# Low-rank factors and first weight tiles of the second stage prepared in the first, terms spread, launch order changed

### What is the reference?

```python
# stage A: x = layernorm(x + A(x))
approx_up = x @ up_w.T                       # 128 wide
delta = x @ gate_w.T - local_point
approx_out = approx_up @ local_approx_output.T
for m in 1..6:                               # Taylor terms
    dterm = exp(log|delta| * m - discount_factor[m-1])   # signed for odd m; 0 beyond 2.5 for m > 4
    approx_out += (dterm * approx_up) @ fuse_weight[:, :, m-1].T
A = approx_out + (silu(x @ ffn_gate_w.T) * (x @ ffn_up_w.T)) @ ffn_down_w.T      # hidden 1248
# stage B: x = layernorm(x + B(x)), hidden 1376, low rank 16
lin(x, w, a, b) = x @ w.T + 2.0 * (x @ a.T) @ b.T
B = lin(silu(lin(x, w1, A1, B1)) * lin(x, w3, A3, B3), w2, A2, B2)
# stage C: x = layernorm(x + mamba2_scan(x)); stage D: x = layernorm(x + ternary_ffn(x))
```

### What was edited?

Stage A gets buffers that live on into B (`Front`): raw and split weight tiles, the low-rank factors `left` and `right`, and `a2`. The factors are loaded in seven chunks through a buffer of A and split beside A's tiles. Near A's end the first two weight tiles of B are loaded, folded and split. The second half's norm moves from A's end into B's first pass, in steps (`early`, `late_turns`). In A the first half of x is transposed and its Taylor projections made before the second half is transposed; their weights are loaded ahead of the second half of x, and their low part moves from VectorE to GpSimd. The split of the fuse weights moves to ScalarE (high) and into tiles 0 to 2 on VectorE (low). The Taylor terms on GpSimd are spread over five tiles. In C, in the last unit of a group, one matmul pair (`seg(u, 1)`) goes behind `in_g(u, 0)`.

```diff
+    def chunks(self):
+        w = self.RW // 4
+        beside = ((0, 2), (0, 5), (0, 8), (1, 2))
+        right = [("right", self.right, slice(w * i, w * (i + 1)), slice(64, 96), beside[i]) for i in range(4)]
+        m = 2 * D + B_PAD // 2
+        return right + [("left", self.left, slice(0, 2 * D), slice(32, 64), (1, 5)),
+                        ("left", self.left, slice(2 * D, m), slice(32, 64), (1, 8)),
+                        ("left", self.left, slice(m, self.LW), slice(32, 64), (1, 9))]
...
-        early = HalfNorm(sh, ctx, f"{kind}_in", 1) if kind == "D" else None
+        early = HalfNorm(sh, ctx, f"{kind}_in", 1) if kind != "A" else None
...
             if kind == "A":
                 sp.dma_start(sh.ident[:, :], sh.ident_dram).then_inc(x0_in[0], 16)
                 sp.dma_start(sh.x[:, 0:HT, :], A["x"][:, 0:HT, :]).then_inc(x0_in[0], 16)
+                sp.dma_start(tay_raw[:, :], A["tay"]).then_inc(tay_in, 16)
                 sp.dma_start(sh.x[:, HT:TT, :], A["x"][:, HT:TT, :]).then_inc(x0_in[1], 16)
-                sp.dma_start(tay_raw[:, :], A["tay"]).then_inc(tay_in, 16)
...
             if kind == "B":
-                sp.dma_start(left_raw[:, :], extra["left"]).then_inc(left_in, 16)
-                sp.dma_start(right_raw[:, :], extra["right"]).then_inc(right_in, 16)
-                for n in range(TL):
...
+                for n in range(2, TL):
...
+            def load_front():
+                for n in range(2):
+                    sp.wait_ge(free13, 2 * TL - 1 + n)
+                    sp.dma_start(raw13[:, n, :], A["B13"][n, :, :]).then_inc(front.raw13_in[n], 16)
+                    sp.wait_ge(free2, 2 * TL - 1 + n)
+                    sp.dma_start(raw2[:, n, :], A["B2"][n, :, :]).then_inc(front.raw2_in[n], 16)
...
+        TERMS = (((), (1, 2), (3,), (4,), (5,), (6,)), ((1, 2), (3,), (4,), (5,), (6,), ()))
...
+            def front_tiles():
+                for n in range(2):
+                    fold13(n, n)
+                    v.wait_ge(fold_done, 2 * n + 2)
+                    v.wait_ge(up_mm, 2 * TL - 1 + n)
+                    v.tensor_scalar(w13h[:, n, :], raw13[:, n, :], 1.0, None, ALU.mult).then_inc(front.w13_hi, 1)
+                for n in range(2):
+                    fold2(n, n)
+                v.wait_ge(fold2_done, 1)
+                v.wait_ge(down_mm, 2 * TL - 1)
+                v.tensor_scalar(w2h[:, 0, :], raw2[:, 0, :], 1.0, None, ALU.mult).then_inc(front.w2_hi, 1)
...
-                v.tensor_copy(fuse_h[:, :, :], fuse_raw[:, :, :]).then_inc(tay_hi, 1)
-                v.wait_ge(tay_hi, 2)
-                v.tensor_tensor(fuse_l[:, :, :], fuse_raw[:, :, :], f32(fuse_h[:, :, :]), ALU.subtract)\
-                 .then_inc(tay_ready, 1)
...
+                    if kind == "A" and hf == 0 and isinstance(n, int) and n < 3:
+                        v.wait_ge(tay_hi, 2)
+                        for m in ((0, 1, 2), (3, 4), (5, 6))[n]:
+                            v.tensor_tensor(fuse_l[:, m, :], fuse_raw[:, m, :], f32(fuse_h[:, m, :]), ALU.subtract)\
+                             .then_inc(fuse_ready, 1)
...
+            if kind == "A":
+                front_tiles()
             half_sum(1)
+            if kind == "A":
+                return
...
-                    if kind == "A" and isinstance(n, int) and n < 2:
...
-                        for m in (range(1, 4), range(4, ORDERS + 1))[n]:
+                        for m in TERMS[hf][n]:
...
             if kind == "A":
-                for hf in range(2):
-                    pe.wait_ge(x0_in[0], 32)
...
+                x0_turn(0)
                 pe.wait_ge(x0_ready, KT)
                 pe.wait_ge(tay_ready, 1)
-            if kind == "B":
-                pe.wait_ge(packed, 3)
-                fold_up(0, 0)
-                fold_up(1, 1)
-                pe.wait_ge(packed, 5)
-                fold_down(0, 0)
-                fold_down(1, 1)
-                pe.wait_ge(fold2_done, 2)
...
+                    if hf == 0:
+                        x0_turn(1)
...
-                    if turns:
+                    if turns and late:
+                        pe.wait_ge(fold2_done, n + 2)
+                        for k in (2 * n - 8, 2 * n - 7):
+                            nm.turn(pe, k, turn_bank(hf, n, k))
+                    if turns and not late:
                         pe.wait_ge(nm.x_ready, 2 * n - 6)
                     if folds and not (isinstance(n, int) and n + 2 >= TL):
                         fold_up(n + 2, par)
+                    if turns and late:
+                        pe.wait_ge(nm.x_ready, 2 * n - 6)
...
                     for m in range(ORDERS + 1):
+                        if hf and m == 3:
+                            pe.wait_ge(packed, 5)
+                            pe.wait_ge(hid_done, 2 * TL)
+                            fold_up(0, 0)
+                            fold_up(1, 1)
...
+                    if hf:
+                        fold_down(0, 0)
+                        fold_down(1, 1)
                 down(hf, TL - 1, (TL - 1) % 2, False, True)
-            if kind != "D":
+            if kind == "B":
                 for k in range(KT):
                     norms[1].turn(pe, k, sh.bank[k])
...
                 if not u.first:
                     seg(u, 0)
+                    if not u.group_ended:
+                        seg(u, 1)
+                in_g(u, 0)
+                if u.group_ended:
                     seg(u, 1)
-                in_g(u, 0)
                 in_g(u, 1)
```

More of the change, by code:

```diff
@@ L115, in __init__ @@
         self.ahead = None
+        self.front = None
         self.x = ctx.enter_context(nc.sbuf_tensor("x_tokens", [P, TT, D], F32))
@@ L223, in __init__, with sem @@
         self.above_done, self.w13_ready = sem("above_done"), sem("w13_ready")
+class Front:
+    LW, RW = 2 * D + B_PAD, 2 * B_PAD + D
+    def __init__(self, nc):
+        self.ctx = ExitStack()
+        sb = lambda n, shape, dt=F32: self.ctx.enter_context(nc.sbuf_tensor(f"front_{n}", shape, dt))
+        self.semaphores = []
+        def sem(name):
+            self.semaphores.append(nc.alloc_semaphore(name=f"front_{name}"))
+            return self.semaphores[-1]
+        self.raw13, self.raw2 = sb("raw13", [P, 2, 2 * D]), sb("raw2", [P, 2, D])
+        self.w13h, self.w13l = sb("w13h", [P, 2, 2 * D], F32R), sb("w13l", [P, 2, 2 * D], F32R)
+        self.w2h, self.w2l = sb("w2h", [P, 2, D], F32R), sb("w2l", [P, 2, D], F32R)
+        with nc.sbuf_tensor("front_points", [P, 5 * HALF], F32) as points:
+            self.points = points
+        self.left = sb("left", [LORA_ROWS, 5 * HALF], F32R)
+        self.right = sb("right", [LORA_ROWS, self.RW], F32R)
+        self.a2 = sb("a2", [LORA_ROWS, P], F32R)
+        self.raw13_in, self.raw2_in = [sem(f"raw13_in{i}") for i in range(2)], [sem(f"raw2_in{i}") for i in range(2)]
+        self.w13_hi, self.w13_ready = sem("w13_hi"), sem("w13_ready")
+        self.w2_hi, self.w2_ready = sem("w2_hi"), sem("w2_ready")
+        self.lora_in, self.packed_hi, self.packed = sem("lora_in"), sem("packed_hi"), sem("packed")
+        self.fold_mm, self.fold_done = sem("fold_mm"), sem("fold_done")
+        self.fold2_mm, self.fold2_done = sem("fold2_mm"), sem("fold2_done")
+        self.a2_copied = sem("a2_copied")
+    def chunks(self):
[6 more added lines that the diff above has]
+                        ("left", self.left, slice(m, self.LW), slice(32, 64), (1, 9))]
+    PACKED = 7
 def feed_forward(nc, sh, kind, w13_dram, w2_dram, tiles, extra, out_dram=None):
@@ L231, in feed_forward @@
     ahead = sh.ahead
+    if kind == "A":
+        sh.front = Front(nc)
+    front = sh.front
     with Stage(nc) as ctx:
@@ L239, in feed_forward @@
         norms = [HalfNorm(sh, ctx, f"{kind}{hf}", hf) for hf in range(2)]
-        early = HalfNorm(sh, ctx, f"{kind}_in", 1) if kind == "D" else None
+        early = HalfNorm(sh, ctx, f"{kind}_in", 1) if kind != "A" else None
         in_pass = (early, norms[0])
-        if kind == "B":
[L244 to L250, removed]
-        if kind != "D":
[L252 to L255, removed]
+        if kind == "D":
+            raw13, raw2, w13h = ahead.raw13, ahead.raw2, ahead.w13h
+            w2h, w13l, w2l = sb("w2h", [P, 2, D], F32R), None, None
+        else:
+            raw13, raw2 = front.raw13, front.raw2
+            w13h, w13l, w2h, w2l = front.w13h, front.w13l, front.w2h, front.w2l
+        if kind == "B":
+            raw13_rest = sb("raw13", [P, TL - 2, 2 * D])
+            raw2_rest = sb("raw2", [P, TL - 2, D])
         gated = sb("gated", [P, 2, HALF])
@@ L264, in feed_forward @@
             extra_in, above_done = ahead.extra_in, ahead.above_done
+            w2_ready = sem("w2_ready")
+        elif kind == "B":
+            ctx.used_semaphores.extend(front.semaphores)
+            raw13_in, raw2_in = front.raw13_in, front.raw2_in
```

(152 more changed lines are left out.)

62 lines of the change are left out of this document (23 added, 39 removed).

### Where does the old version spend its time?

How to read it: one execution, slowest core, us unless ns; L and a number is a source line. 1 busy time by engine, 2 the same in 40 slices (tenths; PEclk the granted TensorE clock), 3 DMA queues, 4 the chain that set the end, 5 groups by cost and what they waited for, 6 DMA issues and landing times. The chain is left out here.

```text
span 2258.3 us, 35600 instructions
## 1 busy us (share of the span) xinstructions
PE 2120.7 (94%) x10769; PEld 1698.0 (75%) x10833; DVE 1728.2 (77%) x2942; ACT 1231.6 (55%) x2207; POOL 690.5 (31%) x418
## 2 busy tenths in 40 slices
PE   7999589978989999999999999999999999988997
PEld 6787478867867777777777777777777777766876
DVE  6444355547868889888888888888888888888886
ACT  2112113434357676776767767777776776763232
POOL 5544044421113324323333332333333323331000
PEclk9999789989999999999999999999999999998999
DMA  4211241313232212221221221221222122112433
GB/s 159 98 43 61 85 137 57 112 55 80 94 108 76 66 62 68 70 66 56 66 80 48 75 80 47 75 80 47 64 76 62 56 80 66 56 52 80 140 126 112
DMA packets 126019, 176.39 MB, mean 78 GB/s; under 512 B 17669, under 2 KB 83717, under 8 KB 125317
## 3 DMA queue, kind: packets, MB, share of 16 engines
q1 hardware_dynamic: 125892, 175.07, 24.7%
HBM read 165.72 MB, written 9.31 MB: 78 GB/s over the span
## 5 line engine op out<-in xcount | busy, mean ns | idle before, releaser
L72 PE MATMUL bank<-xT_hi,C_w_hi 128*128 128x512 f32 x1160 | 477.6, 412 | 16.0 <-POOL C_w_lo L1522 9.1
L73 PE MATMUL bank<-xT_lo,C_w_hi 128*128 128x512 f32 x1160 | 463.6, 400 | 0.0
L74 PE MATMUL bank<-xT_hi,C_w_lo 128*128 128x512 f32 x1160 | 463.2, 399 | 0.0
L1522 POOL TENSOR_TENSOR C_w_lo<-C_raw,C_w_hi 128x512 fp32r<-128x512 f32 x130 | 184.3, 1418 | 779.6 <-ACT C_w_hi L1616 734.2
L1229 DVE SCALAR_TENSOR_TENSOR C_acc<-bank,C_par,C_acc 128x510 f32<-128x510 f32 (+2 forms) x384 | 281.2, 745 | 53.2 <-ACT C_acc L1576 30.5
L1345 DVE TENSOR_TENSOR C_decay<-C_decay,C_cb 128x512 f32<-128x512 f32 x384 | 291.1, 786 | 4.8 <-ACT C_decay L1702 4.8
L72 PEld LDWEIGHTS bank<-xT_hi,C_w_hi 128*128 128x128 f32 x1160 | 223.1, 192 | 71.2 <-POOL C_w_lo L1522 10.4
L74 PEld LDWEIGHTS bank<-xT_hi,C_w_lo 128*128 128x128 f32 x1160 | 222.4, 192 | 52.4
L73 PEld LDWEIGHTS bank<-xT_lo,C_w_hi 128*128 128x128 f32 x1160 | 223.6, 193 | 46.0
L1326 DVE TENSOR_TENSOR C_group_out<-bank,C_group_out 128x512 f32<-128x512 f32 x184 | 126.4, 687 | 111.4 <-PE bank L74 111.4
L72 PE MATMUL bank<-C_out_hi,C_yg_hi 128*128 128x512 f32 x512 | 201.4, 393 | 7.3 <-DVE C_yg_lo L1315 4.9
(11 more groups left out here) (263 smaller groups left out, 4416.8 us busy)
## 6 DMA issues: line engine op xcount, KB each, us to landing
C_raw<-in_Cxg SPq DMA_DIRECT2D x65, 512.0 KB, 3.6
C_cs_second<-cs_rows SPq DMA_DIRECT2D x64, 512.0 KB, 4.6
C_raw_out<-in_Cout SPq DMA_DIRECT2D x64, 256.0 KB, 2.9
ahead_raw<-in_D SPq DMA_DIRECT2D x32, 512.0 KB, 3.6
A_raw<-in_A SPq DMA_DIRECT2D x20, 512.0 KB, 3.6
B_right_raw<-in_D SPq DMA_DIRECT2D x16, 512.0 KB, 3.6
ahead_raw<-in_D SPq DMA_DIRECT2D x32, 256.0 KB, 2.6
cb_rows<-C_decay SPq DMA_DIRECT2D x8, 768.0 KB, 3.2
```

The costliest lines, as they stand in the source:

```text
L72: pe.matmul(out, lh, rh, start=start, stop=False)
L73: pe.matmul(out, lh, rl, start=False, stop=False)
L74: return pe.matmul(out, ll, rh, start=False, stop=stop)
L1522: e.tensor_tensor(w_lo[:, slot, :], raw_at, f32(w_hi[:, slot, :]), ALU.subtract).then_inc(lo_done, 1)
```

### What were the times without the change?

| | |
|---|---|
| measured, median of 3 | 2260.9 us |
| profiled execution's own time | 2260.12 us |
| its span | 2258.3 us |
| TensorE busy (PE) | 2120.7 us, 94% |
| VectorE busy (DVE) | 1728.2 us, 77% |
| ScalarE busy (ACT) | 1231.6 us, 55% |
| GpSimd busy (POOL) | 690.5 us, 31% |

### Faster or slower?

The edit saved 3.0% of the run time.

The changed kernel takes 2191.93 us (median of 4 runs, 2191.04 to 2192.98) against 2258.67 us before in the same comparison: ratio 0.9704, 95% interval 0.9684 to 0.9723. That is 66.7 us less, where 41 us less were forecast. The profiled execution took 2191.96 us, with a span of 2189.8 us.

A forecast was written before the change was run, and what follows sets the result against it. TensorE was taken to set the time in the first two stages, with gains where it stands still. Terms of -23, -9, about -4 and -5 made -41: 2260.9 - 41 = 2220; predicted 2219 us, between 2208 and 2232.

The forecast's parts named there:

- The third stage: Third stage: seven waits for C_ms, 9.1 us, covered by gate matmuls, but that half's decays start later; counted as -5 us.
- The terms: First stage: spreading the Taylor terms on GpSimd removes two waits for A_w13l, 8.1 us, and clock dips behind them; -9 us.
- The seam between the first two stages: 260 to 300 us: 25.2 us idle and 7 us of half-clock work go, less late turns and fold; net -23 us.
- The start: First stage: launching Taylor products before the second half of x hides about 4 of 6.2 us waiting for xT_lo.
- The way to a slower kernel: Extra GpSimd and VectorE steps stretch each of 20 first-stage tiles by 2.5 us, 50 against 41: 2270 us; chance slower 0.02.

### Why the prediction had the direction and missed the size

The forecast was 2219 us, between 2208 and 2232, and the kernel took 2191.93: 66.7 us were gained where 41 were forecast. The direction and every place were right; all four terms were too small.

**The main cause.** The change takes away places where TensorE stood still, and each such place cost more than its wait, because TensorE's granted clock often fell to half behind it. The span lost 68.5 us. About 51 of them are idle time of TensorE (128.7 us before, 78.1 after), and about 18 are the same matmuls done faster (busy 2129.6 us before, 2111.7 after; the figures before are corrected for 64 matmuls that their trace lacks). The mean granted clock rose from 0.968 to 0.983. The forecast had about 38 of idle time (25.2, 8.1, 4 and 5 at the four places, less 4) and 4.5 by the clock, so it missed about 13 on each. That half clock costs time beside the wait was shown by filling a wait, and not removing it, with six useless matmuls at each of seven group ends in the third stage: the kernel became 7.7 us faster, with the clock at 1.00 behind all seven, where it had been 0.60 to 0.79 behind five.

**The third stage: forecast 5, measured 20.3.** This was the worst step. The forecast saw 9.1 us of waits for the group's mean square and cut them to 5, because the decays of the moved half would start later. With that reorder as the only change to the kernel before, it took 2239.5 us against 2259.8. The loop over groups became 18.4 us shorter: at least 6.3 of that by the clock, as the filled kernel shows, and at most 12.1 with the stop itself and with another wait of the loop that became shorter too. The later decays cost nothing that shows: TensorE's longest wait for them in the loop is 4.3 us with either order.

**The terms: forecast 9, measured 13.6.** Spread over five tiles as the only change, they took away both waits for the low weights, 8.1 us, and up to 5.2 us of missing clock in the windows behind them. The forecast gave the clock 1 us.

**The seam between the first two stages: forecast 23, about 31 by the traces.** The mechanism was right. The forecast had 28.7 (25.2 of idle time, 3.5 by the clock), less 5.5 given back; the traces give 38.5, less about 8. What was mis-sized most is what stays there. The forecast left the idle 5.8 us between 250 and 260 us as barrier and restart, and 3.5 us for the slow work at full clock; in fact TensorE stops for 1.9 us and goes on at full clock, and the slow work moved into the two stages. From the end of the first stage's last sum to the second stage's first hidden product it takes 7.1 us instead of 45.6. Of these 38.5 the second stage gives back 4.9, of which 1.6 are TensorE's waits at the two late turns that were put at 2 us each; folds inside the first stage take about 3, put at 1.5. With only the norm put back to the first stage's end the changed kernel was 6.8 us slower, with only the first two weight tiles put back 9.0. If the parts add up, about 15 of the 31 belong to the factors, the wait of 18.2 us that the forecast named first; that share is a difference and was not measured by itself. That TensorE goes on at full clock behind the barrier has some luck in it: behind the same stop of 1.88 us the clock fell when the launch order was put back, and 1.6 us were lost.

**The start: forecast 4, 7.8 by the traces.** The first tile's hidden product came 7.8 us earlier, the second tile's 6.2. With only the launch order put back the first came 2.2 us later again, and the kernel took 4.3 us more (1.8 by the ratio to the kernel before, and not clear of noise there). The rest of the 7.8 lies in what that run left in place. The trace before shows VectorE busy with the split of the fuse weights for 9 us, from 22.0 to 31.1, ahead of the first hidden product; that this is the cause was argued, not run alone.

The four sizes add up to 72.7 us, 6 more than was measured: they come from different traces and comparisons, which agree to about 2 us each.

**The way to a slower kernel**, first-stage tiles stretched by more work on GpSimd and VectorE, did not come: the first stage's two halves became 5.1 and 3.4 us shorter, with all of the added work in them. With the terms spread as the only change they became 6.4 and 6.4 shorter, so the added work cost about 4.3 us, the 3 us of folds among them, and not 50.

### What carries over to other kernels?

Price a stop of the matmul engine from the profile's clock column as well as from its waits: look at the windows behind it, and compare them with a window at full clock that does the same work. (1 - clock) x length is only an upper bound, as it also counts time in which the engine stands still: in the seven windows of the loop it comes to 11.3 us, where filling the waits gave 6.3 and a count of the slow matmuls 9.2. Short waits that return in a loop are worth more than their sum: putting seven matmul pairs behind work that was ready gave 20.3 us, where the waits summed to 9.1. When preparation moves ahead of a barrier, measure what the barrier alone leaves (1.9 us here) rather than keep the idle time that stood around it.

### What was not expected of the hardware?

The clock does not fall behind each stop of the same length. Of seven waits at group ends, two were followed by 1.00 over 8 us (one of them, of 1.26 us, the third), three by 0.79 and two by 0.60 and 0.62; the first of these had waited 1.57 us. Ahead of each of the seven stood sixteen matmuls of one column (1.95 us), so the fall is shown behind both together and not behind a wait of 1.3 us by itself. At the barrier, with full products ahead of it, a stop of 1.88 us was followed by 1.00 in the changed kernel and by 0.57 when the launch order was put back, which cost 1.6 us there. The Trainium skill, TensorE: Matmul & The Clock Gate, section "What's actually happening", says that a gate sets this clock by how busy the engine was of late and knows only a half and a full rate; the spacings of 0.43 and 0.23 us agree with two levels. So a small shift in time somewhere ahead may change what a stop costs (no run here moved a stop and nothing else), and a difference of 1 to 2 us between two kernels may be no more than that.
